# Token transfers and token steps of the FFN blocks placed in other weight chunks

### Which function is being tuned?

```python
def _act_quant(x):
    scale = 127.0 / jnp.clip(jnp.max(jnp.abs(x), axis=-1, keepdims=True), 1e-05)
    xq = jnp.clip(jnp.round(x * scale), -128.0, 127.0) / scale
    return x + jax.lax.stop_gradient(xq - x)
def _bitlinear(x, w):
    return jnp.einsum('bsi,oi->bso', _act_quant(x), _weight_quant(w))
...
    gate = jax.nn.silu(_bitlinear(x, w_gate))
    up = _bitlinear(x, w_up)
    return _bitlinear(gate * up, w_down)
...
x = x + _L0_attn_a_ref(_layernorm(x), ...)
x = x + _L0_ffn_ref(_layernorm(x), w_gate, w_up, w_down)
x = x + _L0_attn_b_ref(_layernorm(x), ...)
x = x + _L0_ffn_ref(_layernorm(x), w_gate, w_up, w_down)
```

### What was edited?

Token loads, residual loads and stores of a block, four transfers each, are issued one per chunk and no longer four at once: token loads with chunks 0 to 3 (before: all behind chunk 5), stores with chunks 5 to 8 (before: 4), residual loads with chunks 14 to 17 (before: 16). In the last down projection the stores come at chunks 2 to 5 and the residual loads at 8 to 11 (before: 4 and 8). The statistics move from chunks 1 to 4 to chunks 3 to 6. The five VectorE steps of a tile, before one call in chunk 8 + 5j, become four calls in chunks 8, 9, 10 and 11 + 5j; the cast follows at 11 + 5j, the transpose moves from 11 + 5j to 13 + 5j, and what comes last (diagonal, spread, row) moves by two chunks. The operations themselves are the same.

```diff
     def at(step, k):
-        first, by = {"stat": (1, 1), "quant": (8, 5), "turn": (11, 5)}[step]
+        first, by = {"stat": (3, 1), "norm": (8, 5), "peak": (9, 5), "scale": (10, 5), "quant": (11, 5),
+                     "turn": (13, 5)}[step]
...
-                            if k == 27:
+                            if k == 29:
                                 spread_scale(G + 1)
...
-                            if k == 6:
+                            if k == 7:
                                 deviations(G + 1)
...
-            def quantise_tokens(G, j):
+            def normalise_tokens(G, j):
+                if j == 0:
+                    dve.wait_ge(S["frs"], G + 1)
+                if 4 * G + j:
+                    dve.wait_ge(S["fqi"], 4 * G + j)
+                dve.tensor_scalar(xn[:, :], tokens(G, j), mv3[:, j, 0:1], rstd[:, j:j + 1],
+                                  ALU.subtract, ALU.mult).then_inc(S["fxn"], 1)
+
+            def largest_of_tokens(G, j):
+                dve.wait_ge(S["fxn"], 4 * G + j + 1)
+                dve.tensor_reduce(am[:, j:j + 1], xn[:, :], AXX, ALU.max,
+                                  apply_absolute_value=True).then_inc(S["fam"], 1)
+
+            def scale_of_tokens(G, j):
                 P = 4 * G + j
                 par = 4 * (G % 2)
...
+            def round_tokens(G, j):
+                P = 4 * G + j
                 dve.wait_ge(S["fsc"], P + 1)
                 if P:
                     dve.wait_ge(S["fcast"], P)
                 dve.tensor_scalar((qi16f if first(G) else qi16)[:, :], xn[:, :], rc[:, j:j + 1], None,
                                   ALU.mult).then_inc(S["fqi"], 1)
...
+                            if at("norm", k) is not None:
+                                normalise_tokens(G + 1, at("norm", k))
+                            if at("peak", k) is not None:
+                                largest_of_tokens(G + 1, at("peak", k))
+                            if at("scale", k) is not None:
+                                scale_of_tokens(G + 1, at("scale", k))
                             if at("quant", k) is not None:
-                                quantise_tokens(G + 1, at("quant", k))
-                            if k == 25:
+                                round_tokens(G + 1, at("quant", k))
+                            if k == 27:
                                 diagonal_scale(G + 1)
-                            if k == 28:
+                            if k == 30:
                                 scale_row(G + 1)
...
-                        if last and c == 4:
-                            store(G - 1)
-                        if last and c == 8:
-                            load_residual(G)
+                        if last and 2 <= c < 6:
+                            store(G - 1, c - 2)
+                        if last and 8 <= c < 12:
+                            load_residual(G, c - 8)
...
-                        if k == 4 and b >= 2:
-                            store(G - 2)
-                        if k == 5 and b + 1 < NBLK:
-                            load_tokens(G + 1)
-                        if k == 16 and b:
-                            load_residual(G - 1)
+                        if k < 4 and b + 1 < NBLK:
+                            load_tokens(G + 1, k)
+                        if 5 <= k < 9 and b >= 2:
+                            store(G - 2, k - 5)
+                        if 14 <= k < 18 and b:
+                            load_residual(G - 1, k - 14)
```

More of the change, by code:

```diff
@@ L1098, in quantise_tokens @@
                                   ALU.mult).then_inc(S["fqi"], 1)
+            def quantise_tokens(G, j):
+                normalise_tokens(G, j)
+                largest_of_tokens(G, j)
+                scale_of_tokens(G, j)
+                round_tokens(G, j)
             def diagonal_scale(G):
@@ L1614, in ffn, with load_tokens, load_residual, store @@
                 G0 = f * NBLK
-                def load_tokens(G):
-                    if G:
+                def load_tokens(G, j):
+                    if G and j == 0:
                         sp.wait_ge(S["fqi"], 4 * G)
[L1619 to L1624, removed]
-                        sp.wait_ge(S["fst"], 64 * G)
[L1626 to L1634, removed]
+                    r = (G - G0) * 512 + j * 128
+                    sp.dma_start(xp[j][:, :], src[r:r + 128, :]).then_inc(S["fx%d" % j], 16)
+                def load_residual(G, j):
+                    if G and j == 0:
+                        sp.wait_ge(S["fst"], 64 * G)
+                    r = (G - G0) * 512 + j * 128
+                    sp.dma_start(xr[j][:, :], src[r:r + 128, :]).then_inc(S["fr%d" % j], 16)
+                def store(G, j):
+                    sp.wait_ge(S["xo"], G * 8 + 5 + j)
+                    r = (G - G0) * 512 + j * 128
+                    sp.dma_start(dst[r:r + 128, :], xr[j][:, :]).then_inc(S["fst"], 16)
                 def load_down(G, last=False):
@@ L1671, in ffn @@
                 load_down(G0 + NBLK - 1, True)
-                store(G0 + NBLK - 1)
+                for j in range(4):
+                    store(G0 + NBLK - 1, j)
                 sp.wait_ge(S["fst"], 64 * (G0 + NBLK))
```

### What does the profiler show before the change?

How to read it: one execution, slowest core, us unless ns; L and a number is a source line. 1 busy time by engine, 2 the same in 40 slices (tenths; PEclk the granted TensorE clock), 3 DMA queues, 4 the chain that set the end, 5 groups by cost and what they waited for, 6 DMA issues and landing times.

```text
span 3758.6 us, 53851 instructions; the slowest of 8 cores (3651.4 to 3758.6 us)
## 1 busy us (share of the span) xinstructions
PE 3243.2 (86%) x14240; PEld 1285.2 (34%) x14240; DVE 2270.0 (60%) x3064; ACT 1863.1 (50%) x3262; POOL 448.3 (12%) x413
## 2 busy tenths in 40 slices
PE   4888788886899999986878888888978999999998
PEld 2322233323344444433322222222233334344443
DVE  4575667774568564633787777777833657464441
ACT  3678655566335343322237777777863334242320
POOL 0211588890000000000000000000000000000000
PEclk9988998887899999997989999999999878888887
DMA  6554455564444445554000000000123334443534
GB/s 186 191 157 146 132 174 170 168 179 151 163 147 167 164 165 174 172 183 148 6 6 7 1 7 7 7 1 1 24 82 144 133 129 141 157 146 124 174 125 155
DMA packets 121786, 442.82 MB, mean 118 GB/s; under 512 B 15264, under 2 KB 15520, under 8 KB 121120
## 3 DMA queue, kind: packets, MB, share of 16 engines
q1 hardware_dynamic: 81808, 292.57, 23.0%
q0 software_dynamic: 39696, 146.82, 13.3%
HBM read 395.16 MB, written 58.72 MB: 121 GB/s over the span
## 4 chain that ended last, share of the span: by engine, by line
PE 62%; DVE 12%; issue 10%; ACT 8%; DMA 6%; POOL 1%; SPq 1%; DVEq 0%; ACTq 0%; POOLq 0%
PE PA L694 9%; PE PB L694 9%; PE PA L520 8%; PE PA L540 7%; PE PA L735 7%; PE PA L467 6%; PE PB L735 6%; PE PB L492 5%; DVE mx L1185 3%; ACT E L941 3%; PE PB L460 2%; PE PB L577 2%; ACT sil L990 1%; DMA win<-wg 1%; DMA betaT<-beta 1%
## 5 line engine op out<-in xcount | busy, mean ns | idle before, releaser
L941 ACT ACTIVATE E<-PA 128x512 bf16<-128x512 f32 (+3 forms) x1664 | 911.6, 570 | 415.1 <-PE PA L520 296.6
L1185 DVE TENSOR_REDUCE mx<-PB 128x2 f32<-128x1024 f32 (+3 forms) x780 | 884.4, 1156 | 258.2 <-PE PB L492 198.0
L540 PE MATMUL PA<-E,Vp 128*128 128x512 bf16 (+3 forms) x1664 | 652.4, 393 | 52.8 <-DVE QB L1160 21.2
L694 PE MATMUL PB<-xT,WGU 128*128 128x512 bf16 x2048 | 501.8, 412 | 24.0 <-DVE tgb L1397 14.4
L520 PE MATMUL PA<-QA,KA 65*128 65x512 bf16 (+1 forms) x832 | 337.3, 407 | 72.6 <-ACT E L941 65.8
L520 PE MATMUL PA<-QB,KB 128*128 128x512 bf16 (+1 forms) x832 | 314.3, 378 | 81.0 <-ACT E L941 77.4
L467 PE MATMUL PA<-actT,WQK 128*128 128x512 bf16 x1024 | 344.5, 404 | 36.7 <-DVE QB L1160 10.8
L492 PE MATMUL PB<-KA,QA 64*128 64x512 bf16 (+3 forms) x780 | 305.7, 392 | 24.9 <-DVE mx L1185 23.4
L694 PEld LDWEIGHTS PB<-xT,WGU 128*128 128x128 bf16 x2048 | 211.8, 104 | 311.5 <-issue 191.6
L994 ACT ACTIVATE hab<-H 128x512 f32<-128x512 f32 x256 | 161.3, 630 | 309.0 <-DVE H L1408 309.0
L492 PE MATMUL PB<-KB,QB 64*128 64x512 bf16 (+3 forms) x780 | 306.7, 393 | 0.0
(11 more groups left out here) (165 smaller groups left out, 3613.3 us busy)
## 6 DMA issues: line engine op xcount, KB each, us to landing
WGU<-wgu_t SPq DMA_DIRECT2D x254, 512.0 KB, 3.5
WD<-wd_t SPq DMA_DIRECT2D x128, 512.0 KB, 3.7
win<-wg POOLq DMA_DIRECT2D x64, 512.0 KB, 4.9
win<-wu POOLq DMA_DIRECT2D x64, 512.0 KB, 4.5
win<-wd POOLq DMA_DIRECT2D x64, 512.0 KB, 4.7
X<-x SPq DMA_DIRECT2D x8, 2048.0 KB, 11.8
wgu_t<-wtr POOLq DMA_DIRECT2D x64, 256.0 KB, 2.6
wd_t<-wtr POOLq DMA_DIRECT2D x32, 256.0 KB, 3.4
```

Of the source, the lines that this page charges most:

```text
L540: pe.matmul(OB[group % 2][:, c0:512], Vc[:, kt, c, 64 * hl:64 * hl + 128], E[t % 4][:, c0:512], start=(kt == 0), stop=last, skip_group_che ...
L694: mm = pe.matmul(GU[G % 2][:, b * 512:(b + 1) * 512], w[:, u * D + ic * 128:u * D + (ic + 1) * 128], xT_of(G)[:, ic * 512:(ic + 1) * 512], ...
L941: act.activation(E[t % 4][:, c0:512], SB[t % 2][:, c0:512], AF.Exp, scale=0.125).then_inc(S["exp"], 1)
L1185: dve.tensor_reduce(mx4[:, qt, :, ch], ps[:, :, 0:w], AXX, ALU.max).then_inc(S["aread"], 1)
```

### What were the times without the change?

| | |
|---|---|
| measured time, median of 3 runs | 3678.4 us (3674.22 to 3686.1) |
| span of the profiled execution, slowest core (7) | 3758.6 us |
| span of core 0 in the same execution | 3651.4 us |
| granted TensorE clock, cores 0 to 3 / 4 to 7 | 0.938 / 0.904 |
| TensorE busy (matmul), core 7 | 3243.2 us, 86% |
| VectorE busy | 2270.0 us, 60% |
| ScalarE busy | 1863.1 us, 50% |
| chain that ended last | PE 62%, DVE 12%, issue 10%, ACT 8%, DMA 6% |

### What was predicted before the run?

The prediction took FFN blocks to be bound by TensorE, except where VectorE holds it up. It subtracted 37 us for late loads and 4 us for stores and residual loads: 3678.4 - 37 - 4 = 3637.4 us, range 3610 to 3662.

### What happened to the run time?

New time over old: 0.9747, so faster.

| | before | after |
|---|---|---|
| measured time, median of 4 runs | 3682.25 us (3678.4 without the fourth) | 3588.78 us |
| ratio of the times, 95% interval | | 0.9747 (0.9729 to 0.9765) |
| span of the profiled execution, slowest core | 3758.6 us | 3585.7 us |
| granted TensorE clock, medians of cores 0 to 3 / 4 to 7 | 0.938 / 0.904 | 0.946 / 0.944 |
| chain that ended last | PE 62%, DVE 12%, DMA 6% | PE 57%, DVE 15%, DMA 4% |

What follows compares the result with a forecast made beforehand.

Steps and rivals of the forecast that it cites:

- Late loads: First three blocks of both FFNs: VectorE waits for token loads issued behind chunk 5; issuing them earlier saves 37 us.
- The division of the token steps: Token steps in the FFN blocks: splitting removes no work, VectorE's lack against TensorE stays, only spread; counted no gain.
- a microsecond for the later transposes and scale row: Between blocks 0 and 1: later turns and scale row (29 and 30, not 27 and 28) may cost a microsecond.
- Stores and residual loads: Both FFNs: spreading these transfers shortens TensorE's waits for down weights (longest kind 3.8 us), saving 4 us.
- The clock: TensorE: smaller gain if less rest lowers the granted clock, larger if it no longer dips behind stalls; no size.
- The way to the other side: First four chunks: slow transfers cost TensorE some 3 us in each of six blocks, clock falls; about 3695 us; slower 0.03.

### Why was the prediction right on the side and wrong on the size?

The prediction was 3637 us, with 3610 to 3662 as its range; measured were 3588.78. The direction was right. The gain, 93 us, was more than twice the 41 us of the sum. The gains below are differences of a kernel's median core, 3661.8 us before and 3569.2 after; those of single parts are good to a few us.

**The main cause of the outcome.** TensorE lost its waits for VectorE and for transfers in the FFNs, and the slow matmuls behind them, and four parts of the change did this. Put in alone, the early token loads gave 39.4 us, the divided token steps 20.5, the stores and residual loads one per chunk in the last down projection 18.3, and the same within the blocks 17.6; all together gave 92.6. Taken out of the finished change, the early loads cost 34.9 us and the division 20.6; the other two were not taken out. On core 0 the two FFNs together became 93.9 us shorter, TensorE's waits in them 61.7. Against the sum, the stores and residual loads brought 32 us more than counted and the division 20.5 more; these two terms are the miss.

**Late loads: right, the size in part by luck.** The prediction said that VectorE, which runs its program in order, stood at the statistics of a tile whose load was issued behind chunk 5, and that 37 us of this reach TensorE. With the early loads alone the kernel was 39.4 us faster, and VectorE's 50.0 us of idle on core 0 before these loads are gone. The size was right partly because errors met. The waits proper were 5.0, 3.9 and 8.5 us in the three blocks of the first FFN on core 0 (17.4 us, so about 35 for both FFNs), and 1.9 to 2.2 us of slower matmuls followed each, some 12 us in all that the prediction left out. Against that, with the stall gone VectorE's own backlog showed as a wait of 3.14 us where it had been 2.5, in the first block, and the waits for gate and up weights on core 2 rose by 5.5 and 1.1 us in the two FFNs.

**The division of the token steps: wrong, counted as 0, measured 20.5 us.** This is the step whose reasoning failed: "The split of the token steps removes no work", so that "what it lacks against a full-clock TensorE in those chunks stays, only spread". The operations are the same, but two things changed. Undivided, one tile put all of its steps between two uses of VectorE by TensorE's chunks, and 2.5 to 3.2 us of it got through the two chunks of slack that PSUM gives, once per block, mostly with some 1.7 us of slower matmuls behind. And VectorE was through with the same operations sooner: five chunks with a tile went from 18.27 to 17.42 us, below the 17.7 us that TensorE needs. Most of the difference is time between dependent steps. Undivided, VectorE goes from the start of one step to the start of the one that reads its result in 0.91 us (normalising to largest), 1.40 (largest to scale) and 0.33 (last scale step to rounding); divided, an operation of the chunk that doesn't depend on it starts after 0.72, 1.13 and 0.17. In the kernel with all but the division, core 2 (timeline of VectorE):

```profile
1000.28 0.81 DVE L1073 TENSOR_SCALAR xnf<-xp,mv,rstd 128x1024 f32<-128x1024 f32 x1
1001.19 1.22 DVE L1076 TENSOR_REDUCE am<-xnf 128x1 f32<-128x1024 f32 x1
1002.59 0.15 DVE L1081 TENSOR_SCALAR am<-am 128x1 f32<-128x1 f32 x1 [0.17 <-DVE am L1076]
```

and in the kernel after:

```profile
994.02 0.81 DVE L1072 TENSOR_SCALAR xnf<-xp,mv,rstd 128x1024 f32<-128x1024 f32 x1
994.74 0.68 DVE L1411 TENSOR_TENSOR tgb<-PA,s_bc 128x512 f32<-128x512 f32 x1
...
997.51 1.21 DVE L1077 TENSOR_REDUCE am<-xnf 128x1 f32<-128x1024 f32 x1
998.64 0.68 DVE L1411 TENSOR_TENSOR tgb<-PA,s_bc 128x512 f32<-128x512 f32 x1
```

These three differences sum to 0.62 of the 0.85 us. The other 0.23 us is no matter of the division but of the moved transpose. With the early loads alone, once in five chunks VectorE waits 1.11 us for silu and not 0.88, in the chunk where ScalarE also evicts the transpose, for 1.01 us (timeline of ScalarE, core 2):

```profile
1011.98 1.01 ACT L834 ACTIVATE xT<-PB 128x1024 bf16<-128x1024 f32 x1
1012.88 0.62 ACT L990 ACTIVATE sil<-tgb 128x512 f32<-128x512 f32 x1
```

With the divided steps alone the transpose comes two chunks later, where VectorE normalises the next tile before it scales the gate, and ScalarE is free again 0.38 us before silu can start:

```profile
1026.39 1.01 ACT L835 ACTIVATE xT<-PB 128x1024 bf16<-128x1024 f32 x1
1027.77 0.63 ACT L991 ACTIVATE sil<-tgb 128x512 f32<-128x512 f32 x1 [0.38 <-DVE tgb L1411]
```

The Trainium skill, on the page "VectorE: DVE Perf Modes", section "The DRAIN you can't avoid", says that an operation that reads what the one before it on VectorE wrote is safe only with a semaphore or another operation in between; this kernel has the semaphore. That such a pair is also spaced wider is read from the rows above (0.91 us against 0.72).

The prediction also named a microsecond for the later transposes and scale row between blocks 0 and 1, outside its sum. Between these two nothing came: TensorE's wait for the diagonal is 3.17 us in the kernel before (core 0) and in the kernel after (core 2). Behind blocks 1 and 2 of the first FFN TensorE now waits 0.8 and 0.5 us for the spread scale (s_bc).

**Stores and residual loads: right in mechanism, sized far too low.** The prediction said that transfers issued one per chunk shorten TensorE's waits for down weights, and counted 4 us for both FFNs. Measured were 18.3 us in the last down projection and 17.6 within the blocks, 35.9 in all, so this is by size the largest error of the sum. The 4 us came from one row of waits for down weights (3.8 us). Both FFNs have two such waits each (3.8 + 2.7 us in the second, 2.8 + 6.6 in the first), the matmuls behind a wait are mostly slower, and the burst within the block was not priced. It delays the token loads of the third block (VectorE had the first tile 3.6 us sooner once the stores stood behind the loads) and the weights of the fourth (on core 2 the waits fell from 6.2 to 1.3 us). Whether taking the transfers apart or moving them does it is open, as every run did both.

**The clock: named as a possibility, left out of the sum.** The prediction had two ways for it, lower when TensorE rests less, or no more dips behind the stalls. The second came. In the third block of the second FFN on core 0 the granted clock was 0.76 and 0.83 behind waits of 2.55 and 8.77 us, and in that block of the finished kernel it is 1.00. The mean over the FFN on core 0 rose, from 0.96 to 0.99 in the first and from 0.97 to 0.99 in the second, so the lesser rest didn't lower it there. An estimate of its worth on core 0 is 18 and 14 us in the two FFNs: they got 48.5 and 45.4 us shorter, and the waits only 30.5 and 31.2. It is no fifth cause beside the four parts; their gains contain it. On core 7 before, the weight loads behind 8.43 us started 0.43 us apart (512 columns at 1.2 GHz), and matmuls at the granted clock of 1.00 follow each other 0.216 to 0.218 us apart, so the clock has two levels there. The Trainium skill, on the page "TensorE: Matmul & The Clock Gate", section "What's actually happening", says that the clock of an idle array is gated to half of its pulses and that activity lifts the gate; the trace agrees, with 0.43 us behind the wait.

**The way to the other side did not come.** The prediction feared that loads and weights, 1 MB per chunk in the first four chunks, come too slowly, at some 3 us of waits in each of six blocks. In the finished kernel TensorE's waits for gate and up weights were 1.9 + 1.4 us in the first FFN on core 2, and none stands in the list for the second. With the early loads alone they did rise, by 5.5 and 1.1 us in the two FFNs, less than the loads gained.

### What carries over to other kernels?

When an engine in front of the bottleneck does side work in order with the main work, compare its time per chunk with the bottleneck's, and not only the work: side work in small parts between independent operations cost less here (17.42 against 18.27 us for five chunks, 0.62 of the difference since no step stood right behind the one whose result it reads) and did not break through the buffers. In one queue, a burst of transfers delays all behind it; one per chunk, and those that are waited for first, was worth 36 us here. And price a wait of TensorE with the slower matmuls behind it: here mostly 1.7 to 2.2 us on top of waits from 2.5 us up, though at times none.

### What was not expected of the hardware?

Not every wait brought the clock down. Behind 1.09 us (before) and 1.70 us (after) of idle, 24 matmuls took 5.34 and 5.54 us, and 24 behind 0.27 us of idle took 5.34 too; behind 2.55 us of idle, 16 took 5.30 where 3.62 is the full clock. And a wait of the same 3.14 us, in the same chunk on the same core, was followed by 16 matmuls in 3.80 us in the kernel with the early loads alone, and in 5.30 us in the kernel with all but the division (granted clock 1.00 and 0.76 around them). So the dip behind a wait of 3 us comes in one run and not in another.
